# Pair sums of a CIN layer made by accumulating transfers from DRAM instead of by matmuls

## What was changed

From group 3 on, no matmul makes pair sums. The turned fields of a group (two transposes instead of four: all 32 fields by four columns in full fp32, and the tail's two parts) are copied to `xs`, written twice in a row to a DRAM buffer `spread_x`, and read back: four plain transfers put x_h into all 128 rows x 4 pieces of `pair_u`, and one transfer that GpSimd issues adds x_m onto them. ScalarE squares `pair_u` from SBUF twice, once into PSUM and once, rounded, into `z_hi`. The tail goes through `spread_t` to `xt_tail`. A group is turned three groups ahead instead of two. The order of the shifts k in `pick` and the first filter's rows becomes k // 4, k % 4, and the diagonal is scaled to fit. GpSimd's subtraction for the low part of x falls away.

```diff
@@ sync (SP) queue @@
+            for n in range(TURNED_SUMS, GROUPS):
+                i = n - TURNED_SUMS
+                sp.wait_ge(evacuated, n + 1)
+                twice = bass.AP(spread_x.tensor, spread_x[i, 0, 0].offset, [[P, P], [FIELDS * D_GROUP * P, 2], [1, P]])
+                sp.dma_start(twice, xs[:, n % 2, 0:P].unsqueeze(1).to_broadcast([P, 2, P])).then_inc(x_spread, 16)
+                sp.dma_start(spread_t[i].rearrange("r (d b) -> (r d) b", b=P), xs[:, n % 2, P:2 * P]).then_inc(t_spread, 16)
+                sp.wait_ge(x_spread, 16 * (i + 1))
+                sp.wait_ge(squared, 2 * KQ * (n - 1) - 2)
...
+                fields = spread_x[i, 0:FIELDS, :].unsqueeze(1).to_broadcast([FIELDS, KQ, D_GROUP * P])
+                for k in range(K_SHIFTS):
+                    sp.dma_start(pair_u[k * FIELDS:(k + 1) * FIELDS, n % 2, :, :], fields).then_inc(u_begun, 16)
+                sp.wait_ge(t_spread, 16 * (i + 1))
...
+                rows = xt_tail[:, n % 2, :].bitcast(f32)
+                sp.dma_start(rows[TAIL_AT:TAIL_LO_AT, :], spread_t[i]).then_inc(tail_in, 16)
+                sp.dma_start(rows[TAIL_LO_AT:ROWS, :], spread_t[i, 0:TAIL]).then_inc(tail_in, 16)
@@ gpsimd @@
+            def add_others(n):
+                i = n - TURNED_SUMS
+                pool.wait_ge(u_begun, 16 * K_SHIFTS * (i + 1))
+                others = bass.AP(spread_x.tensor, spread_x[i, 0, 0].offset,
+                                 [[KQ * D_GROUP * P, K_SHIFTS], [D_GROUP * P, FIELDS], [1, KQ * D_GROUP * P]])
+                nc.gpsimd.dma_start(pair_u[:, n % 2, :, :].rearrange("p k n -> p (k n)"), others,
+                                    accum_op=ALU.add).then_inc(u_summed, 16)
...
-                    if c == 0 and g + 2 < GROUPS:
-                        make_tail(g + 2)
-                        x_low_part(g + 2)
-                    if c == 1 and g + 2 < GROUPS:
-                        tail_low_part(g + 2)
...
+                    if c == (0 if g else 1) and g + AHEAD < GROUPS:
+                        make_tail_spread(g + AHEAD)
+                    if c == 1 + (not g) and g + AHEAD < GROUPS:
+                        tail_low_spread(g + AHEAD)
+                    if c == ADD_CHUNK and TURNED_SUMS <= g + 2 < GROUPS:
+                        add_others(g + 2)
                     add_products(D_GROUP * g + c)
@@ tensor @@
+            def turn_spread(n):
+                pe.wait_ge(x_high, n + 1)
+                pe.wait_ge(evacuated, n)
+                pe.wait_ge(low_squared, KQ * (n - 1))
+                pe.wait_ge(tail_low_made, n + 1 - TURNED_SUMS)
+                nc.tensor.transpose(ps_u[:, 0:P], rows_n[:, n % 2, :, :].rearrange("p f d -> p (f d)"), ident[:, :])
+                nc.tensor.transpose(ps_u[:, P:2 * P].bitcast(f32r), tail_n[:, n % 2, :, :, :].rearrange("p r f d -> p (r f d)"),
+                                    ident_r[:, :]).then_inc(turned, 1)
...
-                        if s in sums_at(g):
+                        if s in sums_at(g) and g + 1 < TURNED_SUMS:
                             pair_sums(g + 1, sums_at(g)[s])
...
-                    if g + 2 < GROUPS and s == TURN_AT:
-                        turn(g + 2)
+                    if g == 0 and s == TURN_AT:
+                        turn(2)
+                    if g + AHEAD < GROUPS and s == (TURN_AT if g else TURN_FIRST_AT):
+                        turn_spread(g + AHEAD)
@@ scalar @@
-            for src, dst in (w0_a, w0m), (w0_b, w0m_b):
-                act.dma_start(dst[:, :, :], src[0:KQ * P, :].rearrange("(k p) n -> p k n", p=P)).then_inc(w0_in, 16)
             for u in ACT_UNITS:
                 for src, dst in table_loads(u):
                     act.dma_start(dst, src).then_inc(table_in[u], 16)
+            for src, dst in (w0_a, w0m), (w0_b, w0m_b):
+                for k in range(K_SHIFTS):
+                    shifts = src[k * P:(k + 1) * P, :].rearrange("(q h) n -> h q n", h=FIELDS)
+                    act.dma_start(dst[k * FIELDS:(k + 1) * FIELDS, :, :], shifts).then_inc(w0_in, 16)
...
+            def rows_spread(n):
...
+                nc.scalar.activation(rows_n[:, n % 2, :, :], emb[:, t, :, d0:d0 + D_GROUP], ACT.Copy).then_inc(x_high, 1)
...
+            def evacuate_spread(n):
+                act.wait_ge(turned, n + 1)
...
+                nc.scalar.activation(xs[:, n % 2, :], ps_u[:, 0:2 * P], ACT.Copy).then_inc(evacuated, 1)
+
+            def square_spread(n, kq):
+
+                k, sums_u = KQ * n + kq, pair_u[:, n % 2, kq, :]
+                act.wait_ge(u_summed, 16 * (n + 1 - TURNED_SUMS))
+                act.wait_ge(low_squared, k)
+                nc.scalar.activation(ps_u[:, :], sums_u, ACT.Square).then_inc(squared, 1)
+                act.wait_ge(l1_steps, KQ * (n - 1) + kq + 1)
+                nc.scalar.activation(z_hi[:, kq, :], sums_u, ACT.Square).then_inc(squared, 1)
```

More of the change, by code:

```diff
@@ L48 @@
 X_HIGH_AT, T_HIGH_AT, HIGH_AT = 0, 4, 13
+TURNED_SUMS, AHEAD, TURN_FIRST_AT = 3, 3, 14
+SPREAD_FIRST_AT, ADD_CHUNK = 10, 2
 LOW_AT, S1_AT = 13, 15
@@ L144, in cin_tower @@
         pick_t = sb("pick_t", [P, KQ, FIELDS])
+        xs = sb("xs", [P, 2, 2 * P])
+        rows_n = sb("rows_n", [P, 2, FIELDS, D_GROUP])
+        tail_n = sb("tail_n", [P, 2, 2, TAIL, D_GROUP], f32r)
+        spread_x = nc.dram_tensor("spread_x", (GROUPS - TURNED_SUMS, 2 * FIELDS, D_GROUP * P), f32).ap()
+        spread_t = nc.dram_tensor("spread_t", (GROUPS - TURNED_SUMS, 2 * TAIL, D_GROUP * P), f32).ap()
         c1_hi = sb("c1_hi", [P, 2, D_GROUP * P], f32r)
@@ L194, in cin_tower @@
         h2 = w1_flat[:, HID1 // P * BATCH:(HID1 + HID2) // P * BATCH].rearrange("p (k b) -> p k b", b=BATCH)
+        pair_u = w1_flat.rearrange("p (a k n) -> p a k n", a=2, k=KQ)
+        xt_tail = z_lo_first
         s_half = sb("s_half", [P, 2 * P])
@@ L226, in cin_tower @@
         y_full, y_ready, stored = map(sem, ("y_full", "y_ready", "stored"))
-        W0_DMAS, DENSE_DMAS, MLP_DMAS = 4, 2, 5
+        x_spread, t_spread, u_begun, u_summed = map(sem, ("x_spread", "t_spread", "u_begun", "u_summed"))
+        tail_in, tail_cleared, tail_low_made = map(sem, ("tail_in", "tail_cleared", "tail_low_made"))
+        W0_DMAS, DENSE_DMAS, MLP_DMAS = 2 * K_SHIFTS + 2, 2, 5
         unit_banks = [banks[i] for i in (5, 0, 3, 4, 6, 7)]
@@ L283, in _ @@
                          allow_slow_non_contiguous=True).then_inc(mlp_in, 16)
+            for n in range(TURNED_SUMS, GROUPS):
[6 more added lines that the diff above has]
+                sp.wait_ge(squared, 2 * KQ * (n - 1) - 2)
+                if i == 0:
+                    sp.wait_ge(w1_lo_ready, ACT_PIECES)
+                    sp.wait_ge(w1_lo_late, PIECES - ACT_PIECES)
+                fields = spread_x[i, 0:FIELDS, :].unsqueeze(1).to_broadcast([FIELDS, KQ, D_GROUP * P])
+                for k in range(K_SHIFTS):
+                    sp.dma_start(pair_u[k * FIELDS:(k + 1) * FIELDS, n % 2, :, :], fields).then_inc(u_begun, 16)
+                sp.wait_ge(t_spread, 16 * (i + 1))
+                if i < 2:
+                    sp.wait_ge(tail_cleared, 1)
+                else:
+                    sp.wait_ge(l1_steps, KQ * (n - 2) + 1)
+                rows = xt_tail[:, n % 2, :].bitcast(f32)
+                sp.dma_start(rows[TAIL_AT:TAIL_LO_AT, :], spread_t[i]).then_inc(tail_in, 16)
+                sp.dma_start(rows[TAIL_LO_AT:ROWS, :], spread_t[i, 0:TAIL]).then_inc(tail_in, 16)
             sp.wait_ge(y_ready, 2)
@@ L340, in tail_low_part, with make_tail_spread, tail_low_spread @@
                                         op=ALU.subtract).then_inc(staged, 1)
+            def make_tail_spread(n):
+                if n % GROUPS_TILE == 0:
+                    pool.wait_ge(gathered[n // GROUPS_TILE], 16 * FIELDS)
+                t, d0 = n // GROUPS_TILE, D_GROUP * (n % GROUPS_TILE)
+                if n == TURNED_SUMS:
+                    pool.wait_ge(tail_high, n)
+                if n == TURNED_SUMS + 1:
+                    pool.wait_ge(staged, 2 * (TURNED_SUMS - 2))
+                if n >= TURNED_SUMS + 2:
+                    pool.wait_ge(tail_low_made, n - 1 - TURNED_SUMS)
+                raw = tail_raw[:, n % 2, :, :].rearrange("p d f -> p (d f)").rearrange("p (f d) -> p f d", d=D_GROUP)
+                nc.gpsimd.tensor_tensor(out=raw, in0=emb[:, t, 0:TAIL, d0:d0 + D_GROUP], in1=emb[:, t, TAIL:2 * TAIL, d0:d0 + D_GROUP],
+                                        op=ALU.mult).then_inc(tail_made, 1)
+            def tail_low_spread(n):
+                pool.wait_ge(tail_high, n + 1)
+                raw = tail_raw[:, n % 2, :, :].rearrange("p d f -> p (d f)").rearrange("p (f d) -> p f d", d=D_GROUP)
+                nc.gpsimd.tensor_tensor(out=tail_n[:, n % 2, 1, :, :], in0=raw, in1=tail_n[:, n % 2, 0, :, :].bitcast(f32),
+                                        op=ALU.subtract).then_inc(tail_low_made, 1)
+            def add_others(n):
[5 more added lines that the diff above has]
```

(74 more changed lines are left out.)

## The computation

```python
e = stack([tbl_f[ids[:, f]] for f in range(32)], axis=1)      # b=512, h=32 fields, d=32
def _cin_forward(x0, filters):                                  # two filters, 128 maps each
    prev = x0
    for W in filters:
        z = einsum('bhd,bmd->bhmd', x0, prev).reshape(b, h * m, d)
        prev = relu(einsum('bpd,pn->bnd', z, W[0])); outs.append(prev)
    return sum(concatenate(outs, axis=1), axis=-1)              # (512, 256)
h = concatenate([_cin_forward(e, (filter_0, filter_1)), dense_ctx], axis=1)
h = maximum(h @ W_top1 + b_top1, 0); h = maximum(h @ W_top2 + b_top2, 0)
y = h @ W_top3
```

## The kernel as it stood

| | |
|---|---|
| median of 3 runs | 902.78 us (902.05 to 902.9) |
| profiled execution, its own time | 903.07 us |
| span of the profile | 901.3 us |
| PE busy | 889.2 us (99%) |
| DVE busy | 763.1 us (85%) |
| ACT busy | 767.2 us (85%) |
| POOL busy | 731.0 us (81%) |
| granted TensorE clock, mean | 0.998 |
| moved by DMA | 9.22 MB |

### Profiler output for the unedited kernel

The page is one execution under the profiler, slowest core; times in us unless marked ns, Lnnn a source line. Parts: engine busy times, 40 slices in busy tenths (PEclk is TensorE's granted clock), DMA queues, the critical chain, the costliest instruction groups (busy, mean ns, idle before and its releaser), DMA issues.

```text
span 901.3 us, 14616 instructions
## 1 busy us (share of the span) xinstructions
PE 889.2 (99%) x3985; PEld 727.4 (81%) x3985; DVE 763.1 (85%) x2392; ACT 767.2 (85%) x2456; POOL 731.0 (81%) x607
## 2 busy tenths in 40 slices
PE   8899999999999999999999999999999999999998
PEld 8578888888888888888888888888888888888874
DVE  6878888888888888888988888888888888888992
ACT  2788998988898998889999888999898889898852
POOL 6689888888898888889888888977778777777760
PEclk9999999999999999999999999999999999999999
DMA  9200000000000000000000000000000000000000
GB/s 233 75 4 4 4 3 4 3 4 4 4 3 3 4 4 4 3 4 3 4 2 4 4 3 4 2 2 1 1 1 1 1 1 1 1 1 1 1 1 0
DMA packets 11229, 9.22 MB, mean 10 GB/s; under 512 B 4426, under 2 KB 9818, under 8 KB 11147
## 3 DMA queue, kind: packets, MB, share of 16 engines
q1 hardware_dynamic: 5579, 4.98, 2.2%
q0 software_dynamic: 3520, 1.81, 1.3%
q10 hardware_dynamic: 2048, 1.50, 0.7%
HBM read 8.28 MB, written 0.00 MB: 9 GB/s over the span
## 4 chain that ended last, share of the span: by engine, by line
PE 97%; ACT 1%; DVE 1%; issue 1%; POOL 0%; POOLq 0%
PE bank L430 26%; PE bank L438 26%; PE bank L431 26%; PE bank L410 3%; PE bank L421 3%; PE bank L422 3%; PE bank L424 3%; PE bank L549 1%; PE bank L402 1%; PE bank L513 1%; PE bank L416 1%; PE bank L504 1%; PE bank L527 1%; PE bank L536 0%; PE bank L505 0%
## 5 line engine op out<-in xcount | busy, mean ns | idle before, releaser
L716 ACT ACTIVATE sb_prod<-bank,sb_emb 128x128 f32<-128x128 f32 x2036 | 575.1, 377 | 82.3 <-PE bank L438 77.4
L971 DVE SCALAR_TENSOR_TENSOR sb_acc<-bank,sb_emb,sb_acc 128x128 f32<-128x128 f32 x1792 | 503.2, 342 | 53.2 <-PE bank L438 52.8
L430 PE MATMUL bank<-sb_w_hi,sb_c_hi 128*128 128x512 f32 x1024 | 403.2, 394 | 0.7 <-ACT sb_c_hi L697 0.7
L438 PE MATMUL bank<-sb_w_hi,sb_c_lo 128*128 128x512 f32 x1024 | 399.4, 390 | 0.0
L431 PE MATMUL bank<-sb_w_lo,sb_c_hi 128*128 128x512 f32 x1024 | 399.2, 390 | 0.0
L303 POOL TENSOR_TENSOR sb_gpair<-sb_prod 128x1024 f32<-128x1024 f32 x128 | 307.5, 2402 | 96.7 <-ACT sb_prod L716 96.4
L430 PEld LDWEIGHTS bank<-sb_w_hi,sb_c_hi 128*128 128x128 f32 x1024 | 192.5, 188 | 41.0 <-ACT sb_c_hi L697 1.0
L438 PEld LDWEIGHTS bank<-sb_w_hi,sb_c_lo 128*128 128x128 f32 x1024 | 192.2, 188 | 41.2
L431 PEld LDWEIGHTS bank<-sb_w_lo,sb_c_hi 128*128 128x128 f32 x1024 | 192.7, 188 | 40.2
L306 POOL TENSOR_TENSOR sb_gsum<-sb_gpair 128x512 f32<-128x512 f32 x128 | 175.7, 1372 | 10.0
L292 POOL DMA_INDIRECT sb_emb<-tbl,sb_ids x110 | 107.1, 973 | 22.0 <-issue 9.6
(11 more groups left out here) (126 smaller groups left out, 462.9 us busy)
## 6 DMA issues: line engine op xcount, KB each, us to landing
sb_emb<-tbl,sb_ids POOLq DMA_INDIRECT x110, 2.4
sb_prod<-tbl SPq DMA_DIRECT2D x9, 120.0 KB
sb_wt<-W_top SPq DMA_DIRECT2D x2, 512.0 KB
sb_prod<-tbl SPq DMA_DIRECT2D x3, 140.0 KB
sb_gpair<-tbl ACTq DMA_DIRECT2D x3, 140.0 KB
sb_gfold<-tbl ACTq DMA_DIRECT2D x2, 140.0 KB
sb_w0m<-w_a ACTq DMA_DIRECT2D x1, 256.0 KB
sb_w0m_b<-w_b ACTq DMA_DIRECT2D x1, 256.0 KB
```

The source lines that it names most:

```text
L430: nc.tensor.matmul(bank[:, :], hi, w1_hi[:, cols], start=True, stop=False)
L438: nc.tensor.matmul(bank[:, :], lo, w1_hi[:, cols], start=False, stop=True).then_inc(full, 1)
L716: last_product = nc.scalar.activation(prod[:, k % PROD_RING, cols], bank[:, cols], ACT.Copy, scale=emb[:, t, h, d0 + c:d0 + c + 1])
L971: nc.vector.scalar_tensor_tensor(out=so_far, in0=bank[:, j * MAPS:(j + 1) * MAPS], scalar=emb[:, t, h, d:d + 1], in1=before, op0=ALU.mult, ...
```

## Measured

Run time went up by 61.5%.

The changed kernel takes 1458.12 us (median of 4 runs, 1455.69 to 1459.71) against 902.57 us: a ratio of 1.615, 95% interval 1.613 to 1.617. The forecast was 879 us, faster; its range ended at 918 us.

The account below looks back on a forecast made before the run. TensorE was taken to bound the kernel, its steady-group chain being back-to-back matmuls. 902.8 - 26.7 (matmuls removed) + 2 (turn) + 1 (start) = 879 us, range 872 to 918.

Parts of the forecast that it names:

- The step that failed: Transfers per group: at the first slice's 233 GB/s, adding 1 MB onto the copied rows takes 4 to 8 us.
- The other half of the comparison: Addition issued in chunk 2, near step 10 of 16: some 9 to 12 us left before the next group's first square.
- The rival: First square of each group: addition at quarter rate, 16 us; ScalarE and TensorE wait 4 us; +116 us, 995 us; slower 0.26.
- The saving: TensorE's chain: four pair-sum matmuls a group removed, 0.23 us each, 0.92 us x 29 = 26.7 us.
- 1 us at the start: Start: group 0 has more to turn and eight loads are issued where two stood, +1 us.
- The turn: TensorE, each group: two transposes, one full fp32, estimated 0.35 us against 0.28 us for four; +2 us over 29 groups.
- Loads of 1 MB per group: Four-fold copy out of DRAM: about 4 us per group, with more than half a group available.
- it still fits, barely: Other engines against a 25.3 us group: ACT 23.4, DVE 22.2, POOL 23.2 us; POOL loses 0.53, gains 1 to 1.5 us.

## Looking back

### Why the prediction was wrong

**The main cause.** The transfer that adds x_m onto the pair sums, 1 MB per group in one piece whose outermost count is 4, ran on 4 of the 16 DMA engines (DMA share 0.25 to 0.28) and took 27.1 us from issue to landing. Some 11 us after its issue TensorE ran dry, and it stood 17.7 us on average, 29 times. Cutting the same transfer into four of 32 rows each, nothing else, raised the share to 0.90, the landing to 7.0 us a piece, and the kernel from 1458 to 948 us. That is 510 of the 555.5 us. Two transfers with an outermost count of 2 stayed at a share of 0.27 and the kernel took 1577 us, so it isn't the number of transfers that counts. The Trainium skill, "DMA: Bandwidth & Descriptors", section "Why a DMA increments its semaphore by 16 and not by 1", says that a transfer is spread over the largest number of engines up to 16 that divides the slowest dimension of both its sides, and that such a smaller set moves round for GpSimd's queue: by that rule 4 engines for one piece, 16 for pieces of 32 rows, two and two for the halves. The traces agree in all three (shares of 0.25 to 0.28, 0.90 and 0.27).

**The step that failed.** The forecast priced the addition of 1 MB at 4 to 8 us from the 233 GB/s of the start. That rate was reached by many loads at once, at a DMA share of nine tenths; this was one transfer of another shape. It moved 1 MB in 27.1 us, 39 GB/s. The other half of the comparison was off by less: the forecast had 9 to 12 us between the issue and the next group's first square, and ScalarE wanted the sums after 8.1 us on average. A landing in 4 to 8 us would have been hidden, at the long end only just. The access pattern that stood in the diff, [[..., 4], [..., 32], [1, 2048]], was not read for how it would be divided.

**The rival named the place and missed the size.** It was said that an addition at a quarter of the plain rate would hold ScalarE at the first square of each group, and TensorE with it: 16 us, 4 us of waiting a group, 995 us. The place was right; the wait was 18.8 us. But the transfer had both few engines and slower packets. Without the addition the same piece took 18.5 us (0.46 us for a packet of 8 KB) and the kernel 1212 us; with it 27.1 us (0.63 us). So the addition as such costs a third of the landing and 246 us of the time. Spreading the transfer, with the addition kept, takes away 510 us: the shape weighs more.

**What was left out.** Two costs follow from the stop and from the slow transfer. First the clock: in the group looked at, TensorE is idle from about 693 us, the clock was granted at 0.50, that is 1.2 GHz, from 698 us, and the first matmuls after the stop were 0.43 us apart instead of 0.23. Against a run in which only a quarter of the addition was made (872.9 us of span, the same 3,811 matmuls) TensorE is idle for 526.2 instead of 16.7 us, +509.5, and busy for 930.0 instead of 856.2 us, +73.8: together the 583.3 us between the two spans. Of the 73.8 us some 68 are the lower clock: 339 matmuls started at 0.50, most of them 0.43 us apart. Second, the small copy of the next group's rows landed in 18.0 us beside the addition and in 3.0 us in that other run. The four loads queue behind it, which is one reason why issuing the one transfer two chunks earlier brought 1091 us and not the time before the change: GpSimd then waited 195 us for these loads, ScalarE still 102 us for the addition, and VectorE was busy for 871 us instead of 757.

**What was right.** The saving: 26.7 us for the removed matmuls, less 2 us for a dearer turn and 1 us at the start, gave 879 us. With three quarters of the additions left out, and all else in place, the kernel took 874.7 us, 27.6 us less than before. The turn was the term that was off: its two transposes took 0.17 us of the chain instead of the 0.28 us of four before, so it gave back some 3 us over 29 groups where 2 were charged. Loads of 1 MB per group cost nothing that shows there, and VectorE, ScalarE and GpSimd kept up (GpSimd with one issue a group).

**What stays after the shape is mended.** Four pieces at their old place leave 948 us: ScalarE still waits 81 us, because the last piece lands 10.4 us after the first issue, on average, and the sums are wanted after 7.7 us; and the issues cost GpSimd 95.4 us instead of 36.0. Issued one chunk (four steps of a group) earlier the waiting is gone and the kernel takes 951 us: VectorE's two sums of SBUF operands, 3.1 and 3.0 us on average instead of 0.85 and 0.68, ended 0.56 us after the GpSimd sum that they met, and VectorE was busy for 884 us instead of 763. With the one transfer issued two chunks earlier they took 2.8 us each. The forecast's "it still fits, barely" looked at busy times alone and could not see that. The Trainium skill, "SBUF — State Buffer", section "SBUF: two separate sides", says that an operation of VectorE with two SBUF inputs and one of GpSimd that reads SBUF exclude each other for a whole instruction; the trace agrees: these sums waited, and a sum with one operand in PSUM kept its 0.67 us beside the same work of GpSimd. That these sums are what holds the kernel at 951 us was read from the timelines and the chain of waits (VectorE has 32% of it) alone; no run moved them, so it is not shown. Whether a placement or shape exists that is faster than 902.6 us was not tried.

### What to carry to other kernels

Price a transfer by its own shape: read its outermost counts on both sides, and take the rate from a row of the same shape, queue and kind, not from the busiest slice of the page. A DMA share that stands at a round fraction of 16 engines while something waits, like the 0.25 to 0.28 here, is a sign of a transfer that isn't spread; cutting it so that each piece has an outermost count of 32 on both sides, as here, tells at once. And when work moves onto GpSimd, look at which operations of VectorE with two SBUF operands it will meet, not only at the sum of its busy time.

### What the runs showed of the hardware

- An adding transfer with packets of 8 KB took 0.63 us a packet and engine, a plain one of the same shape 0.46 us (medians).
- A small copy on another queue suffered beside the long transfer: the copy of 128 KB in pieces of 512 B landed in 18.0 us beside the addition on four engines, 7.8 us beside four pieces on all, 3.0 us where only one of the four was made. In the packet records four 512 B packets of it and of its neighbour (64 KB, 24.8 us) come about every 0.65 us once the other engines are through with theirs: one for each of the four packets of 8 KB.
- GpSimd's issue of the adding transfer took 1.24 us on average for 1 MB in one piece, 3.3 us for the four pieces. The record of the sum behind the four issues is 3.59 us long instead of 2.4, but in the group looked at it begins at 509.07 us, before the issuing ends at 510.24, and from there to its end 2.42 us pass: the sum itself was no slower.
